# Both batches' probabilities times values in one stretch before the last projection block, in two halves of one bank

### What does this kernel compute?

```python
x = x + _L0_xattn_ref(_layernorm(x), ctx_1024, ctx_1024, mask, Wq, bq, Wk, bk, Wv, bv, Wo, bo)

def _L0_xattn_ref(query, key, value, mask, Wq, bq, Wk, bk, Wv, bv, Wo, bo):
    q = _split_heads(query @ Wq + bq)          # B=128, H=16, 32 x 32
    k = _split_heads(key @ Wk + bk)            # 257 x 32 per head
    v = _split_heads(value @ Wv + bv)
    scores = einsum('bhqd,bhkd->bhqk', q, k) / sqrt(DK)
    scores = where(mask == 0, -1e9, scores)
    p = softmax(scores)
    x = einsum('bhqk,bhkd->bhqd', p, v)
    return x.transpose(0, 2, 1, 3).reshape(...) @ Wo + bo
```

### Which lines change?

The values of batch 0 move from between blocks 4 and 5 to just before the values of batch 1, behind block 6. Each batch writes its own 128 columns of bank OUT, so only the first of them waits for VectorE's taking out (`o_done`). VectorE takes both out behind the second half of the context split, when the second stretch is done.

```diff
@@ VectorE: out(h)
-                    dve.wait_ge(pv_mm, b + 1)
-                    dve.tensor_tensor(ot[:, :, at:at + S], ps[:, OUT, 0:P].rearrange("p (g q) -> p g q", g=C),
+                    dve.wait_ge(pv_mm, p * 2)
+                    dve.tensor_tensor(ot[:, :, at:at + S], ps[:, OUT, h * P:(h + 1) * P].rearrange("p (g q) -> p g q", g=C),
@@ VectorE: order of a step
                 norm(1)
-                out(0)
                 if ahead:
                     split(p + 1, 1 - par, 1)
                 elif project:
 
                     dve.wait_ge(w["xl_in"], 16)
                     layer_norm(dve, w["xl"], w["xl"], w, w["xn2_done"], w["ln2_step"], 0)
+                out(0)
                 out(1)
@@ TensorE: values(h)
                     pe.wait_ge(v_done, p * 4)
-                    wait(pe, o_done, b)
+                    if h == 0:
+                        wait(pe, o_done, b)
@@
-                                i = pe.matmul(ps[j * DK:(j + 1) * DK, OUT, g * S:(g + 1) * S],
+                                i = pe.matmul(ps[j * DK:(j + 1) * DK, OUT, h * P + g * S:h * P + (g + 1) * S],
@@ TensorE: order of a step
                 transposes(0)
                 project_block(4)
-                values(0)
                 project_block(5)
                 transposes(1)
                 project_block(6)
+                values(0)
                 values(1)
                 project_block(7)
```

### What did one profiled run look like?

How to read it: one execution, slowest core, us unless ns; L and a number is a source line. 1 busy time by engine, 2 the same in 40 slices (tenths; PEclk the granted TensorE clock), 3 DMA queues, 4 the chain that set the end, 5 groups by cost and what they waited for, 6 DMA issues and landing times. The chain is left out here.

```text
span 2721.9 us, 62171 instructions
## 1 busy us (share of the span) xinstructions
PE 2635.6 (97%) x23072; PEld 2161.8 (79%) x23072; DVE 1522.3 (56%) x4741; ACT 1056.4 (39%) x2326; POOL 615.4 (23%) x1138
## 2 busy tenths in 40 slices
PE   6999999999999999999999999999998899999998
PEld 5888888888888888888888888888886777777776
DVE  8546555655555556555555554555555565545545
ACT  3333333333333333334333333343335443443442
POOL 2022222222222222222222222222222221212222
PEclk9999999999999999999999999999998999999999
DMA  5421121111111211211112111111122011110101
GB/s 189 144 89 52 50 71 55 50 66 55 55 50 50 73 53 50 66 59 51 50 50 75 51 50 66 60 50 50 54 70 101 17 48 47 46 46 7 39 31 47
DMA packets 80058, 162.33 MB, mean 60 GB/s; under 512 B 9476, under 2 KB 25860, under 8 KB 80004
## 3 DMA queue, kind: packets, MB, share of 16 engines
q1 hardware_dynamic: 80004, 161.59, 17.8%
HBM read 136.39 MB, written 25.17 MB: 59 GB/s over the span
## 5 line engine op out<-in xcount | busy, mean ns | idle before, releaser
L549 POOL TENSOR_TENSOR b_qb_hi<-b_qt,b_one 32x128 fp32r<-32x128 f32 x512 | 209.9, 410 | 1427.1 <-PE b_ps L801 1392.0
L673 DVE SCALAR_TENSOR_TENSOR b_kt_lo<-b_ps,bk,b_kt_hi 128x512 fp32r<-128x512 f32 x256 | 192.5, 752 | 578.1 <-ACT b_kt_hi L584 572.7
L62 PE MATMUL b_ps<-wv_hi,split_hi 128*128 128x512 f32 x1024 | 428.4, 418 | 0.0
L62 PE MATMUL b_ps<-split_hi,wk_hi 128*128 128x512 f32 x1024 | 404.6, 395 | 3.3 <-PEq L151 1.7
L62 PE MATMUL b_ps<-wv_hi,split_lo 128*128 128x512 f32 x1024 | 405.2, 396 | 0.0
L62 PE MATMUL b_ps<-wv_lo,split_hi 128*128 128x512 f32 x1024 | 404.5, 395 | 0.0
L62 PE MATMUL b_ps<-split_lo,wk_hi 128*128 128x512 f32 x1024 | 404.1, 395 | 0.0
L62 PE MATMUL b_ps<-split_hi,wk_lo 128*128 128x512 f32 x1024 | 403.9, 394 | 0.0
L601 ACT ACTIVATE b_pr<-b_sm,b_low 128x257 f32<-128x257 f32 x512 | 257.8, 505 | 295.9 <-DVE b_low L664 295.9
L591 ACT COPY v<-b_ps 128x512 f32<-128x512 f32 x256 | 150.3, 587 | 563.0 <-PE b_ps L62 563.0
L584 ACT ACTIVATE b_kt_hi<-b_ps,bk 128x512 fp32r<-128x512 f32 x256 | 176.5, 690 | 342.1 <-PE b_ps L62 342.1
(11 more groups left out here) (177 smaller groups left out, 4526.6 us busy)
## 6 DMA issues: line engine op xcount, KB each, us to landing
raw<-ctx_dram SPq DMA_DIRECT2D x128, 514.0 KB, 4.1
b_mask_raw<-mask_dram SPq DMA_DIRECT2D x256, 64.2 KB, 1.8
raw<-x_scratch SPq DMA_DIRECT2D x16, 1024.0 KB, 5.8
a_x<-x_dram SPq DMA_DIRECT2D x8, 1024.0 KB, 5.1
q_scratch<-v SPq DMA_DIRECT2D x8, 1024.0 KB, 4.4
b_qt<-q_scratch SPq DMA_DIRECT2D x64, 128.0 KB, 2.1
b_x<-x_dram SPq DMA_DIRECT2D x32, 256.0 KB, 2.7
x_scratch<-row SPq DMA_DIRECT2D x32, 256.0 KB, 2.0
```

Source lines behind the costliest of these rows:

```text
L62: last = eng.matmul(out, w(c), m(c), start=(c == 0 and k == 0), stop=(c == C - 1 and k == 2))
L549: pool.tensor_tensor(qb_hi[r, h, :, r], qt[r, par, :, h * S:(h + 1) * S], one[r].unsqueeze(1).to_broadcast([DK, C, S]), ALU.mult).then_inc ...
L673: dve.scalar_tensor_tensor(kt_lo[:, par, n, :, 0:NK], ps[:, PROJ[n % 2], :].rearrange("p (h k) -> p h k", h=2), w["bk"][:, n:n + 1], kt_hi ...
```

### What were the times without the change?

| | |
|---|---|
| time, median of 3 | 2723.32 us (2722.46 to 2723.76) |
| span of the profiled execution | 2721.9 us |
| PE busy | 2635.6 us, 97% |
| PEld busy | 2161.8 us, 79% |
| DVE busy | 1522.3 us, 56% |
| ACT busy | 1056.4 us, 39% |
| POOL busy | 615.4 us, 23% |
| projection matmuls 128x512 (L62), mean of one | 394 to 418 ns |
| values matmuls (L830) | 8192, median 196 ns |
| their span in the trace | 177.4 to 2071.6 us |

### What was predicted before the run?

TensorE was taken as the limit where the change acts. Per pair 0.33 us gained less 0.28 lost is 0.05, over 63 pairs 3 us, less perhaps 0.5 in the last pair: 2721 us, range 2711 to 2731.

### Faster or slower?

About level: a run takes 0.45% more time than it did.

The changed kernel takes 2736.32 us (median of 4, 2734.04 to 2737.0) against 2722.89 us of the kernel before beside it: a ratio of 1.0045, 95% interval 1.0031 to 1.0059. It is 13.4 us slower. The profiled execution took 2736.82 us over a span of 2735.1 us.

The account below looks back on a forecast made before the run.

Parts of the forecast that it names:

- Which wait comes: Second transposes on TensorE: 0.67 us of slack, brought forward 0.90 us, so they must wait for VectorE's normalised rows.
- The size of the stall: TensorE before the second transposes: 0.23 us standing plus 0.05 us handoff, 0.28 us lost per pair.
- The handoff from VectorE to TensorE: From rows ready to second transposes starting: 0.05 us, from the last pair's 2064.66 and 2064.71.
- The gain of the joined stretch: Two values stretches side by side on TensorE pay entering and leaving once: 0.33 us gained per pair.
- its sentence on the other side: Joined stretch saves nothing through waits between halves or fetching 128 matmuls; only the stall stays, 18 us: 2741 us.
- The sum: Per pair, 0.33 us gained less 0.28 us lost: 0.05 us net, 3 us over 63 pairs.
- the prediction's own far cases: 2741 us if the joined stretch saves nothing; 2702 us, the full 21 us gained, if VectorE's chain comes forward.
- The last pair: First values stretch there waits for the second transposes: perhaps 0.5 us off the gain.
- The VectorE work behind the values: Both halves, then the split of the quad, still end within the last projection block and stay off the path.

### Why was the prediction wrong?

**The main cause.** The change is slower by 13.4 us because moving the first batch's values out from between projection blocks 4 and 5 brings the second batch's transposes forward by 0.90 us on TensorE, past the moment at which VectorE has normalised their rows. TensorE then stands still once in each pair, 0.41 us with the slower start behind the stall, and the joined stretch of values gives back only 0.20 us of it. With VectorE normalising ahead of the context split instead of behind it, and nothing else altered, the changed kernel takes 2711.2 us instead of 2736.3: the stall is worth 25 us. With the place of the values alone put back it takes 2725.1 us, ratio 1.0001 to the kernel before.

**Which wait comes: right.** The prediction named the new wait for the normalised rows, from a slack of 0.67 us in the kernel before and 0.90 us of work taken from in front. The trace after shows the second transposes waiting for VectorE's normalising in 62 of the 63 pairs that a projection follows: their gap from the matmul before is 0.59 to 0.60 us in the 60 pairs of the loop and 0.51 us in the first two. The 63rd, in which VectorE has no context left to split, shows the old gap of 0.24 us.

**The size of the stall: this step failed, 0.28 us said, 0.41 measured.** The prediction added 0.23 us of standing (0.90 less 0.67) and 0.05 us of handoff. Two pieces were missing.
- The handoff from VectorE to TensorE was taken from the last pair, 0.05 us. In the loop it is 0.13 to 0.14. The last pair runs outside the loop, and so do the first two, which show 0.06 in the changed kernel too:
```profile
179.67 1.14 DVE L685 TENSOR_SCALAR b_pr<-b_pr,b_rinv 128x256 f32<-128x256 f32 x4
```
```profile
180.36 0.40 PE L62 MATMUL b_ps<-wv_hi,split_lo 128*128 128x512 f32 x1
180.87 1.09 PE L811 MATMUL b_ps<-ident,b_pr 128*128 128x128 f32 x8
181.71 0.48 PE L62 MATMUL b_ps<-wv_hi,split_hi 128*128 128x512 f32 x1
```
  The rows end at 180.81 and the transposes start at 180.87; the gap from the projection before is 0.51 us, in the loop 0.60. Outside the loop the wait is for a constant, in the loop for a register's value worked out by an instruction ahead of the wait. That this is what makes the 0.08 us is read from the difference between pairs of one trace; no run altered it at this place.
- A stall also costs behind its end. The transposes start without weights loaded ahead: their first weight load and first matmul both start at 1336.56, where in the kernel before the load is 0.24 us ahead. From their start to the next projection it is 0.85 us instead of 0.79. The row of the last pair that the prediction stood on had this already: 1.09 us for eight transposes, where an unhindered set takes 1.04. It was read for its start alone.

The weight loads of the kernel before and of the changed one:
```profile
1327.84 1.03 PEld L811 LDWEIGHTS b_ps<-ident,b_pr 128*128 128x128 f32 x8
```
```profile
1336.56 0.85 PEld L811 LDWEIGHTS b_ps<-ident,b_pr 128*128 128x128 f32 x8 [0.64 <-issue]
```

**The gain of the joined stretch: this step failed too, 0.33 us said, 0.20 measured.** The prediction took it that two stretches side by side pay for entering and leaving once and for nothing else. The price of one entering and leaving was right: with all waits put ahead of the first values, the joined stretch takes 1.25 us from its first matmul to the next projection, and the gain is 0.34 us. As the change has it, the second batch's values begin with a wait of their own, and in the loop with arithmetic on a register for it. The stretch takes 1.39 us in the loop and 1.30 in the pairs outside it, the same 128 matmuls; with the joint's waits taken away it takes 1.25 us in both. So the joint costs 0.14 us: 0.05 where the wait is for a constant and 0.09 more in the loop. Taking these waits away made the changed kernel 6.9 us faster (2729.4 us). The timeline of the changed kernel outside the loop:
```profile
184.35 0.40 PE L62 MATMUL b_ps<-wv_hi,split_lo 128*128 128x512 f32 x1
184.68 1.37 PE L831 MATMUL b_ps<-b_pt,v 128*32 128x32 f32 x128
185.98 0.50 PE L62 MATMUL b_ps<-wv_hi,split_hi 128*128 128x512 f32 x1
```
The prediction had this mechanism, but only in its sentence on the other side, as one that would eat the whole gain (2741 us). It eats two fifths.

The same register step in front of a lone stretch costs nothing: there the gap from the last projection matmul is 0.33 us, in the loop and outside it. The Trainium skill, Advanced Engine Details and Errata, Sequencer Loop, says that the sequencer runs control instructions itself while engine instructions go into a queue. The trace fits with this: behind a row of matmuls 0.23 us apart the queue covers the step, behind small ones about 0.009 us apart (0.56 us over 64) it does not. That is a reading of the two cases; how full the queue was, no run here shows.

**The sum.** Both errors, 0.13 us each, point the same way, and the forecast was a small difference of two terms of 0.3 us: 0.33 - 0.28 = +0.05 became 0.20 - 0.41 = -0.21 us per pair, 12.6 us in the 60 pairs of the loop, where 13.4 us were measured in all. The range of 2711 to 2731 us left out the prediction's own far cases, 2741 and 2702 us. That 2736 lies near the first is in part chance: in it the joint eats the whole gain beside a stall of 0.28 us, where the joint ate two fifths and the stall was 0.41. The second, in which early rows alone give the full 21 us, needs two repairs: with VectorE normalising first the kernel takes 2711.2 us, and with the joint's waits gone as well 2703.6 us, 20.7 us under the kernel before beside it.

**The last pair: the other way.** The prediction took 0.5 us off for it, as the first batch's values there wait for the second transposes. From its first score matmul to the output projection it took 13.02 us where the kernel before took 13.57, so it gained 0.55 us. Part of this is TensorE's clock: after its waits in that pair it was granted 0.50 of full speed (the 1.2 GHz level) in the last 3.4 us before the output projection, and 0.86 on average in the last 3.2 us there with the change. How much of the 0.55 us each part makes, no run here shows.

**The VectorE work behind the values: right.** The two takings out back to back do not hold up the output projection: in the loop its operands are ready 1.0 us ahead of it, where they were 1.2 us ahead before. With TensorE's order put back, and the halves of the bank and the later taking out kept, the time is that of the kernel before.

### What carries over to other kernels?

Where work is moved on a saturated engine, everything between its old place and its new one comes earlier by its length: look for each wait there whose slack is smaller than that, and move the producer too (here one line, worth 25 us). Price a new stall by more than its gap: the handoff as it is in the loop, and the slower start of what follows, for which a row of the same wait elsewhere should be read to its end. When two stretches of small instructions are joined, put all their waits ahead of the first; a wait between them that was hidden behind long instructions is not hidden any more.

### What did the runs show of the hardware that was not expected?

- Between two runs of small matmuls, a wait for a register's value that an instruction works out ahead of it costs 0.09 us more than a wait for a constant (1.39 against 1.30 us for the same 128 matmuls); with no wait it is 1.25. How the 0.09 us divides between the arithmetic and the wait, no run here shows.
- VectorE's normalising and its splits are slower while GpSimd expands the queries. Four normalisings take 1.14 us alone and 1.90 when they fall into GpSimd's time; the four operations that make the high parts of a half of the context take 1.82 in it and 1.13 out of it, where the swapped order puts them; and the four that make the low parts, with two tensors from SBUF, take 2.01 where they start in it and 1.67 out of it:
```profile
1343.54 1.80 POOL L549 TENSOR_TENSOR b_qb_hi<-b_qt,b_one 32x128 fp32r<-32x128 f32 x4 [3.10 <-PE b_ps L801]
1345.42 2.04 POOL L554 TENSOR_TENSOR b_qb_lo<-b_qt,b_qb_hi 32x128 fp32r<-32x128 f32 x4
```
  These are GpSimd's rows of the pair shown for the run that normalises first: it is at work from 1343.54 to 1347.46, the normalising from 1345.98 to 1347.88. The Trainium skill, SBUF — State Buffer, in its section SBUF: two separate sides, says that the two engines share a pair of ports, which one of them holds for a whole instruction where VectorE's takes two tensors from SBUF or uses two ports for one. The trace agrees that the two hinder each other, 0.19 us for each normalising (0.76 over four); whether as a lock, no run here shows, though three of the four normalisings start within 0.04 us of one of GpSimd's operations. In the changed kernel, 1.03 us of this lies in the split ahead of the normalising (0.69 us in the high parts, 0.34 in the low), more than the 0.36 us by which the transposes start late. That the stall would vanish without GpSimd there is argued from this and wasn't tried.
